# Alignment in one block: skewed store of the distances, wave begun by blocks, path fetched beside it, product in bf16 addends

## The edit

The HBM buffers of distances and of path marks get 177 rows of 64 per chunk, so that a row stored at row pitch is read back, at a pitch of 176, one step later per chunk; the buffer of distances is filled with zeros at the program's start. Distances are stored and fetched in five blocks of rows (four of 32 and one of 26), the wave and the walk back are cut into five loops at the same steps, and the marks are stored as bf16, already turned round, and fetched back block by block. The context is split into three bf16 addends. Clearing of the skewed tile moves from VectorE to GpSimd, the fetches of distances to ScalarE's queue. The diff, cut to its core (lines that only moved or only rename a semaphore are left out):

```diff
-                                sp.dma_start(cost_d[b * L + lo:b * L + hi, n * 512:(n + 1) * 512], DD[0:rows, m % 4, :]).then_inc(dist_stored, 16)
-                                sp.wait_ge(dist_stored, at(dist_stored, 16 * (m + 1)))
...
-                                    sp.dma_start(CD[lane:lane + 1, k:k + L, :],
-                                                     cost_d[b * L:(b + 1) * L, k * W:(k + 1) * W].rearrange("(o i) w -> o i w", o=1)).then_inc(skewed, 16)
...
-                                sp.dma_start(path_d[b * L:(b + 1) * L, k * W:(k + 1) * W].rearrange("(o i) w -> o i w", o=1),
-                                                 CD[lane:lane + 1, k:k + L, :]).then_inc(path_stored, 16)
...
-                        sp.dma_start(XT[:, 0, :].rearrange("p (b t) -> p b t", b=B), src[0:P]).then_inc(loaded, 16)
...
-                            nc.tensor.matmul(ps[:, c % 8, 0:D], XT[:, 1, c * P:(c + 1) * P], CR[:, b, :], start=True, stop=False)
-                            nc.tensor.matmul(ps[:, c % 8, 0:D], TAILP[:, c * P:(c + 1) * P], CRT[:, b, :], start=False, stop=True).then_inc(pe_out, 1)
...
-                                nc.vector.tensor_copy(to.rearrange("p (k w) -> p k w", w=W),
-                                                      raw.rearrange("p (k w) -> p k w", w=W)[:, :, ::-1]).then_inc(turned, 1)
...
+DTW_CHUNKS = 16
+DTW_STEPS = -(-(L + DTW_CHUNKS - 1) // 8) * 8
...
+                pad = (DTW_STEPS + 1) * 4 // 3
+                sp.dma_start(a["dtw_cost"].rearrange("b (q c d) -> (b q) c d", q=P // B, d=pad),
+                             zeros[:, 0:pad].unsqueeze(1).broadcast_to([P, 12, pad])).then_inc(cost_cleared, 16)
...
+            rows_of = [(0, 32), (32, 64), (64, 96), (96, P), (P, L)]
+            steps_of = [(0, 32), (32, 64), (64, 96), (96, P), (P, NF)]
+            cost_by_row = a["dtw_cost"].rearrange("b (k r w) -> b r k w", k=NC, w=W)
+            cost_by_step = a["dtw_cost"][:, 0:NC * NF * W].rearrange("b (k s w) -> b k s w", k=NC, w=W)
+            path_by_row = a["dtw_path"].rearrange("b (k r w) -> b r k w", k=NC, w=W)
+            path_by_step = a["dtw_path"][:, 0:NC * NF * W].rearrange("b (k s w) -> b k s w", k=NC, w=W)
...
                 seed = tmp("seed", [LN, W])
...
+                CRP = tmp("CRP", [P, 3, B, D], BF16)
...
+                flat = both[:, 80:NF, :].rearrange("p s w -> p (s w)")
+                DD = flat[:, 0:4096].rearrange("p (i n) -> p i n", i=8)
+                C2 = flat[:, 4096:4096 + KD * B * L].rearrange("p (k b l) -> p k b l", k=KD, b=B)
+                rest = flat[:, 4800:4800 + B * D].rearrange("p (b d) -> p b d", b=B)
+                tails = flat[0:TAIL, 5312:5312 + 3 * B * D // 2].bitcast(BF16).rearrange("p (i b d) -> p i b d", i=3, b=B)
+                member_of = CD[:, :, :].rearrange("p s w -> p (s w)").bitcast(BF16)[:, 0:NF * W].rearrange("p (s w) -> p s w", w=W)
+                halves = XT[:, :, :].rearrange("p k t -> p (k t)").bitcast(BF16)
+                CTP = halves[0:3 * TAIL, 2 * T:2 * T + B * D].rearrange("p (b d) -> p b d", b=B)
+                path, path_tail = halves[:, 0:T], halves[0:3 * TAIL, T:2 * T]
+                tiles = [(b, r, n) for r in range(2) for b in range(B) for n in range(2)]
+                with nc.Block() as block:
+                    @block.scalar
+                    def _(act):
+                        for k in range(KD):
+                            ins = nc.scalar.activation(SQ[:, k, :], XT[:, k, :], ACT.Square)
+                        ins.then_inc(squares, 1)
+                        for b in range(B):
+                            nc.scalar.activation(DD[:, b, 0:D], CR[:, b, :], ACT.Square, accum_out=aa[:, b:b + 1])
+                            ins = nc.scalar.activation(DD[0:TAIL, B + b, 0:D], CRT[:, b, :], ACT.Square, accum_out=aa[0:TAIL, B + b:B + b + 1])
+                        ins.then_inc(norms, 1)
...
+                        def fetch(g):
+                            s0, s1 = steps_of[g]
+                            act.wait_ge(dist_stored[g], at(dist_stored[g], 16 * 4))
+                            for b in range(B):
+                                act.dma_start(CD[32 * b + 1:32 * b + 1 + NC, s0:s1, :], cost_by_step[b, :, s0:s1, :]).then_inc(skewed[g], 16)
...
+                        for m in range(4):
+                            act.wait_ge(dist2, at(dist2, m + 1))
+                            nc.scalar.activation(DD[:, m, :], DD[:, m, :], ACT.Sqrt).then_inc(dist, 1)
+                        act.wait_ge(cleared, at(cleared, 1))
+                        fetch(0)
+                        for m in range(4, 8):
+                            b = tiles[m][0]
+                            act.wait_ge(pe_out, at(pe_out, m + 1))
+                            nc.scalar.activation(DD[0:TAIL, m, :], ps[0:TAIL, m, :], ACT.Relu, bias=aa[0:TAIL, B + b:B + b + 1]).then_inc(dist2, 1)
+                            act.wait_ge(dist2, at(dist2, m + 1))
+                            nc.scalar.activation(DD[0:TAIL, m, :], DD[0:TAIL, m, :], ACT.Sqrt).then_inc(dist, 1)
+                        for g in range(1, 5):
+                            fetch(g)
...
+                    @block.tensor
+                    def _(pe):
+                        pe.wait_ge(squares, at(squares, 1))
+                        pe.wait_ge(cst, at(cst, 1))
+                        for m, (b, r, n) in enumerate(tiles):
+                            rows, lo, hi = (TAIL, P, L) if r else (P, 0, P)
...
+                                cols = slice(b * S + n * 512, b * S + (n + 1) * 512)
+                                nc.tensor.matmul(ps[0:rows, m, :], C2[:, k, b, lo:hi], XT[:, k, cols], start=(k == 0), stop=False)
+                                ins = nc.tensor.matmul(ps[0:rows, m, :], ones[:, 0:rows], SQ[:, k, cols], start=False, stop=(k == KD - 1))
+                            ins.then_inc(pe_out, 1)
...
+                        pe.wait_ge(path_in, at(path_in, 16 * (3 + 2 * 7)))
+                        for c in range(NT):
+                            b = c // TPB
+                            if c >= 8:
+                                pe.wait_ge(x_used, at(x_used, c - 7))
+                            for i in range(3):
+                                nc.tensor.matmul(ps[:, c % 8, 0:D], path[:, c * P:(c + 1) * P], CRP[:, i, b, :], start=(i == 0), stop=False)
+                            nc.tensor.matmul(ps[:, c % 8, 0:D], path_tail[:, c * P:(c + 1) * P], CTP[:, b, :], start=False, stop=True).then_inc(pe_out, 1)
...
+                    @block.sync
+                    def _(sp):
+                        sp.dma_start(R[:, 3, :], a["dtw_start"]).then_inc(loaded, 16)
...
+                        sp.wait_ge(cost_cleared, 16)
+                        for g, (lo, hi) in enumerate(rows_of):
+                            for m in range(4 * (g // 4), 4 * (g // 4) + 4):
+                                b, r, n = tiles[m]
+                                if g % 4 == 0:
+                                    sp.wait_ge(dist, at(dist, m + 1))
+                                sp.dma_start(cost_by_row[b, lo:hi, n * 8:(n + 1) * 8, :],
+                                             DD[lo - r * P:hi - r * P, m, :].rearrange("p (k w) -> p k w", w=W)).then_inc(dist_stored[g], 16)
+                        sp.wait_ge(context_split, at(context_split, 8))
+                        for i in range(3):
+                            sp.dma_start(CTP[i * TAIL:(i + 1) * TAIL, :, :], tails[:, i, :, :]).then_inc(path_in, 16)
+                        for g in reversed(range(5)):
+                            (s0, s1), (lo, hi) = steps_of[g], rows_of[g]
+                            s1 = min(s1, NSTEP)
+                            sp.wait_ge(membership_kept, at(membership_kept, 4 + NSTEP - s0))
...
+                                sp.dma_start(path_by_step[b, :, s0:s1, :], member_of[32 * b + 1:32 * b + 1 + NC, s0:s1, :]).then_inc(path_stored[g], 16)
+                            sp.wait_ge(path_stored[g], at(path_stored[g], 32))
...
+                                src = path_by_row[b, lo:hi, :, :]
+                                for to in ([path[lo:hi, :]] if g < 4 else [path_tail[i * TAIL:(i + 1) * TAIL, :] for i in range(3)]):
+                                    sp.dma_start(to[:, b * S:(b + 1) * S].rearrange("p (k w) -> p k w", w=W), src).then_inc(path_in, 16)
...
                     @block.vector
...
+                        nc.vector.tensor_scalar(C2[:, :, :, :], CT[:, :, :, :], -2.0, None, ALU.mult).then_inc(cst, 1)
+                        nc.vector.memset(NL[:, :, 0:1], 0.0)
+                        dve.wait_ge(norms, at(norms, 1))
+                        for m in range(4):
+                            b = tiles[m][0]
+                            dve.wait_ge(pe_out, at(pe_out, m + 1))
+                            nc.vector.tensor_scalar(DD[:, m, :], ps[:, m, :], aa[:, b:b + 1], 0.0, ALU.add, ALU.max).then_inc(dist2, 1)
```

(158 more changed lines are left out.)

4 lines of the change are left out of this document (1 added, 3 removed).

## The computation

```python
D = sqrt(max(|a|^2 + |b|^2 - 2 a @ b.T, 0))        # a: 154 x 256 context, b: 1024 x 256
R[i, j] = D[i, j] + min(R[i-1, j], R[i, j-1], R[i-1, j-1])
# walk back from the last corner to (0, 0), each step to the smallest of the three
# (diagonal, up, left); every visited (i, j) is a member of the path
expanded = zeros(1024, 256).at[j_idx].add(small[i_idx] * valid)
x = x + tanh(g_xattn[2]) * vmap(align_one)(ctx_1024, layernorm(x))
```

## The kernel as it stood

| what | value |
| --- | --- |
| median of 3 runs | 3111.26 us (3110.05 to 3113.01) |
| the profiled execution, its own time | 3109.74 us |
| its span in the profile | 3107.9 us |
| TensorE busy, share of the span | 2020.2 us, 65% |
| VectorE busy, share of the span | 1324.7 us, 43% |
| GpSimd busy, share of the span | 700.9 us, 23% |
| mean granted TensorE clock, share of full speed | 0.796 |

### Profiler output for the unedited kernel

One profiled execution on the slowest core, in us unless ns is written; L12 is line 12 of the kernel. 1 busy time (PEld: TensorE's weight loads), 2 busy tenths in 40 slices (PEclk: granted clock), 3 DMA queues, 4 the chain that ended last, 5 costly groups with the idle time before them and its releaser, 6 DMA issues. The chain is left out here.

```text
span 3107.9 us, 41487 instructions
## 1 busy us (share of the span) xinstructions
PE 2020.2 (65%) x12717; PEld 1427.5 (46%) x12717; DVE 1324.7 (43%) x4240; ACT 793.3 (26%) x2271; POOL 700.9 (23%) x1256
## 2 busy tenths in 40 slices
PE   6966999499777777764585000000168998699597
PEld 3345999344443444444472000000048997344596
DVE  3563111456556555545425167766141111465311
ACT  3420111137533555541012000000001111276132
POOL 0211222125300222220130165122002222155021
PEclk9976999689887998986697555555559999699698
DMA  3116999200013111102472800000229997100396
GB/s 111 34 49 230 340 328 321 92 3 14 13 56 98 37 38 38 37 6 68 138 263 75 17 0 0 0 0 0 32 68 339 324 323 240 32 13 15 114 355 213
DMA packets 244689, 347.61 MB, mean 112 GB/s; under 512 B 34331, under 2 KB 195950, under 8 KB 244043
## 3 DMA queue, kind: packets, MB, share of 16 engines
q1 hardware_dynamic: 225771, 309.83, 32.8%
q0 software_dynamic: 18784, 36.08, 3.4%
HBM read 289.56 MB, written 45.65 MB: 108 GB/s over the span
## 5 line engine op out<-in xcount | busy, mean ns | idle before, releaser
L1057 PEld LDWEIGHTS banks<-e_xt,w 128*128 128x128 f32 x3488 | 416.3, 195 | 7.4 <-issue 1.3
L1057 PE MATMUL banks<-e_xt,w 128*128 128x128 f32 x3488 | 416.6, 278 | 1.2 <-DMA w<-in_L_ffn_w_dram 1.2
L1070 PE MATMUL banks<-w,XN 128*128 128x256 f32 x1744 | 398.7, 381 | 0.0
L2351 PE MATMUL banks<-CR,XT 128*128 128x256 f32 x32 | 19.6, 715 | 532.2 <-DVE XN L2358 532.2
L1070 PEld LDWEIGHTS banks<-w,XN 128*128 128x128 f32 x1744 | 323.6, 191 | 39.6
L1109 ACT ACTIVATE XN<-banks 128x512 f32<-128x512 f32 x180 | 107.5, 597 | 657.2 <-PE banks L1057 657.2
L1884 DVE TENSOR_REDUCE s_part_max<-banks 128x1 f32<-128x512 f32 (+1 forms) x320 | 197.0, 636 | 162.4 <-PE banks L1821 98.2
L2351 PEld LDWEIGHTS banks<-CR,XT 128*128 128x128 f32 x32 | 8.0, 310 | 542.8 <-DVE XN L2358 533.1
L1030 POOL DMA_INDIRECT expert_results<-XN,dest x121 | 119.1, 985 | 590.4 <-DVE XN L1148 483.6
L1026 POOL DMA_INDIRECT XN<-expert_rows,source x121 | 117.6, 972 | 469.2 <-POOLq L753 299.9
L1927 ACT ACTIVATE s_PT<-banks 128x512 f32<-128x512 f32 (+3 forms) x384 | 174.4, 489 | 93.1 <-PE banks L1844 71.0
(11 more groups left out here) (412 smaller groups left out, 3737.1 us busy)
## 6 DMA issues: line engine op xcount, KB each, us to landing
w<-in_L_ffn_w_dram SPq DMA_DIRECT2D x156, 1024.0 KB, 7.8
w<-in_L_ffn_W_dram SPq DMA_DIRECT2D x38, 1024.0 KB, 8.1
w<-in_L_ffn_w_dram SPq DMA_DIRECT2D x48, 512.0 KB, 4.8
expert_rows<-XN SPq DMA_DIRECT2D x5, 2048.0 KB, 8.0
XN<-expert_results SPq DMA_DIRECT2D x16, 512.0 KB, 6.2
XT<-expert_results SPq DMA_DIRECT2D x12, 512.0 KB, 7.8
s_QS<-q_parts SPq DMA_DIRECT2D x96, 64.0 KB, 3.0
s_KS<-k_parts SPq DMA_DIRECT2D x96, 64.0 KB, 3.1
```

The source lines that it names most:

```text
L1057: ins = nc.tensor.matmul(ps[:, H_OUT + par * 2 + f // 4, f % 4 * P:(f % 4 + 1) * P], w1[:, u, k, f * P:(f + 1) * P], xt[:, par, k, :], sta ...
L1070: ins = nc.tensor.matmul(ps[:, Y_OUT[par], 0:D], hT[:, par, f, :], w2[:, u, f, :], start=(f == 0), stop=(f == fc - 1))
```

## Measured

The kernel now needs 4.2% less time.

The changed kernel takes 2982.13 us (median of 4 runs, 2978.56 to 2984.25) against 3111.66 us for the kernel before beside it: a ratio of 0.9583, 95% interval 0.9566 to 0.9599, or 129.5 us less. On the 3111.26 us of the first table the ratio gives 2981.5 us, half a microsecond under the range; the forecast gain was 111 us.

What follows compares the result with a forecast made beforehand. The prediction saw engines taking turns inside the alignment, VectorE waiting 57.3 us before the wave and 55.2 us for the path. Terms 61 + 44 + 18 - 12 = 111 us gave 3000 us, 8 in 10 between 2982 and 3022.

Steps and rivals of the forecast that it cites:

- Path: Between last step back and path's arrival: 32 stores and reload shrink to two stores, two loads, some 13 us; 44 us less.
- Product: Path product on TensorE, 36.87 us at clock 0.50: four bf16 matmuls per tile instead of two f32, half; 18 us less.
- Start of the wave: Before the wave's first step: only four full tiles and one block stand in front; start near 1706, 61 us earlier.
- Given back: Two loops become ten, each started and fetched anew, plus a zero fill at the start: about 12 us lost, an estimate.
- The way to the other side: Small transfers beside the wave slow all 345 steps of both recurrences by 0.4 us, 138 us: 3138 us; given little.

## Afterwards

### Why the prediction was right in direction and short in size

The direction and all three sources of the gain were right: the idle time before the wave, the idle time before the path product, and the product itself. The two profiled executions differ by 126.6 us where 111 were forecast: two terms of the sum, the path and the product, were too small by 9.9 and 8.5 us. The medians differ by 129.5 us, with an interval of 125 to 135, in which the 126.6 lies too.

- **Path, forecast 44 us less, measured 53.9.** This is the step that failed first. The prediction gave the last block's two stores and two loads 13 us, at 1.4 us per issue, the price of a store from one lane (the partition that holds one chunk of 64 columns) in the kernel before (43.58 us for 32). Measured are 5.0 us, from the last step back to the first matmul. Both parts of the 13 were too large: four issues at 1.4 make 5.6 and took 1.6 (0.78 for two stores of 16 lanes each, 0.85 for two loads), and the 7.4 that are left for landing were 3.5. The price per issue depended on the form of the transfer, and it was carried over from another form. The rest of the miss is mostly the first tile of the product, 1.4 us shorter, which no term had.
- **Product, forecast 18 us less, measured 26.5.** "Half" was too little for the bf16 matmuls themselves: at the granted clock of 0.50 (1.2 GHz) a tile took 0.85 us where f32 took 2.30, which over 15 tiles makes 21.8 us, by an estimate from these two figures. It also took the clock of 0.50 as fixed. In bf16 the product ran at 0.50 for its first 3.4 us and at 0.97 (nearly all at 2.4 GHz) after, so TensorE got ahead, VectorE set the pace at 0.45 us per sum (5.90 us for 13), and the whole came down to a quarter, 8.79 us; about 4.7 us of the gain are the clock's. With the product alone put back to f32, the clock stayed at 0.50 and the sums took 35.3 us, just as before the change.
- **Start of the wave, forecast 61 us less, measured 58.7,** as errors that partly cancel. One was not foreseen: the clearing of the skewed tile, moved to GpSimd, holds up VectorE's scaling of the context, 9.78 us instead of 0.48, and with it TensorE's distances. With the clearing held back until the scaling was done, the scaling took 0.48 us and the stretch was 6.7 us shorter. The Trainium skill, "SBUF — State Buffer", section "Who interferes with whom", names `tensor_scalar` among the VectorE operations that can take the port pair shared with GpSimd, and says that whoever issues first holds it for the whole instruction. The trace agrees: the clearing began at 1682.80, the scaling at 1682.84 us, and they ended 0.34 us apart. The other error was on the safe side: from the end of the fourth tile's square roots to the first step of the wave 6 us passed (1710.28 to 1716.23), not 9.
- **Given back, forecast 12 us, measured 12.5,** but that the two agree is luck: no row had priced the 12, which was put to ten loops in place of two and to a fill with zeros. The loops cost the walk nothing, 224.86 us against 224.99. The wave is 2.8 us longer, and by 2.6 to 3.0 in every run made from the changed kernel. The fill delays the first store of the first attention, which stands at 84.52 us before, at 85.53 with the fill left out and between 92.76 and 94.88 with it. From there to the alignment the traces scatter from 1571 to 1580 us, with the fill and without, so how much of the 7.8 us by which the program's start is longer the fill costs in the end is not shown. The 2.5 us after the alignment lie within the scatter of the same stretch in the other runs (827.6 to 831.2 us).
- **The way to the other side,** transfers beside the recurrences slowing all steps, did not occur. The walk, with transfers beside it, is unchanged. The wave's growth was the same when nothing was transferred beside it: 168.7 us, where it took 166.07 before.

The main cause of the measured gain is the form of the transfers: the layout alone is worth 57.1 of the 139.1 us won in the three stretches, against 36.8 us for running the transfers beside the recurrences. Taking the pieces back one at a time, in this order:

| piece | measured by | us |
| --- | --- | --- |
| distances, layout by which a block comes in 2 transfers | fetched by 32 one-lane loads: 96.9 against 53.7 | 43.2 |
| distances, wave begun with the first block | all blocks waited for: 53.7 against 33.4 | 20.3 |
| path, bf16 marks stored already turned round | 32 one-lane stores, in bf16 after the walk: 36.4 against 60.0 before | 23.5 |
| path, layout by which a block goes in 2 stores | all blocks after the walk: 22.5 against 36.4 | 13.9 |
| path, fetched beside the walk | 22.5 against 6.0 | 16.5 |
| product in bf16 addends | product in f32: 35.3 against 8.8 | 26.5 |
| less: 96.9 against 92.1 before, the clearing beside the scaling (6.7) in it | | -4.8 |

They add to 139.1 us, as the three stretches do (58.7 + 53.9 + 26.5), less 12.5 given back. Overlap by blocks carries 36.8 of it, layout 57.1, bf16 50.0. Each figure rests on one trace of either side, and another order of taking back could divide layout and overlap otherwise. The 43.2 holds the stores that belong to the layout, 20 in place of 8, and the first block's early fetch. The 23.5 also holds the two flips that fell away (1.2 us each), the first tile of the product (1.4 us) and the boundary between two blocks of the program.

What stays open is the 2.8 us of the wave. Eight steps take 7.5 to 7.6 us in every full pass of the kernel before; after the change the second and the fourth of the five loops take 7.6 to 8.2 us for eight, the others 7.5 to 7.6, with and without transfers beside them. What slows these two loops was not tried.

### What to carry to other kernels

Before overlapping a transfer with compute, look at its form: a layout in HBM whose pitch makes the skew lets 16 lanes go in one transfer, and was worth more here than starting by blocks. Price a transfer from a row of the same form, by lanes and bytes per piece, not from another transfer of the same data, and its landing apart from its issue: after the last issue of 32 one-lane loads 21.1 us passed until the wave began, and 7.4 us after the last eight of ten fetches of 16 lanes each. And work moved to an idle engine is not free when a short operation that others wait for starts at the same moment: order the two, or look at what its first neighbour in the timeline takes.

### What the runs showed of the hardware

- Beside a clearing by GpSimd of 64x11264 elements (9.48 us), a VectorE operation of 0.48 us that began 0.04 us after it took 9.78 us; held apart from it, the same operation took 0.48 us again. A VectorE memset (64x176) that began 0.05 us after such a clearing took 0.20 us and was not held up.
- The granted clock stayed at 0.50 through 35 us of f32 product with TensorE busy 34.30 of 35.20 us, while the bf16 product of the same tiles went on at 0.97 after 3.4 us at 0.50, and in the run with the clearing held back at 0.96 after 5.9 us. The f32 distances (512 columns each) earlier in the kernel with the f32 product stood at 1.00 between 1696 and 1706 us.
- One issue from SyncE took 8.54 us for the fill of the distances' buffer, 1.36 us for a one-lane store of 154 pieces of 256 bytes, 0.87 us for one of 154 pieces of 128 bytes, and 0.39 us for a 16-lane store of a whole block (0.78 for two).
